# Layer 0 attention: turned outputs and shifts taken by ScalarE and GpSimd, and the causal mask of the second pass set by GpSimd on the probabilities

### Which function is being tuned?

```python
x = L0_attn_x
xn = _layernorm(x, axis=-1)
x = x + _L0_attn_ref(xn, ...) + _L0_ffn_ref(xn, ...)
xn = _layernorm(x, axis=-1)
x = x + _L1_attn_ref(xn, ...) + _L1_ffn_ref(xn, ...)

def _L0_attn_ref(x, Wq, Wk, Wv, Wo):
    HEADS = 16
    scale = d ** (-0.25)
    q = (x @ Wq).reshape(b, t, h, d) * scale
    k = (x @ Wk).reshape(b, t, h, d) * scale
    v = (x @ Wv).reshape(b, t, h, d)
    dot = jnp.einsum('bqhd,bkhd->bhqk', q, k)
    causal = jnp.tril(jnp.ones((t, t), dtype=bool))
    dot = jnp.where(causal[None, None], dot, -jnp.inf)
    attn = jax.nn.softmax(dot, axis=-1)
    out = jnp.einsum('bhqk,bkhd->bqhd', attn, v).reshape(b, t, h * d)
    return out @ Wo
```

### What does the change do?

The rows of ks that multiply the shift hold minus one, so the maxima go in without a sign change. VectorE keeps the 48 reductions, the late maximum and one reciprocal for each unit. GpSimd splits the maxima in three parts and divides the output. ScalarE copies the turned outputs and the turned shift out of PSUM, after both exponentials of the step that follows. TensorE waits for each bank on whoever holds it. The mask products are gone: GpSimd's selection sets the first 128 columns of the four heads' probabilities to zero where the key is later than the query, and the product with the values waits for it. GpSimd's clears and scatters are spread over the units, and the tables of the mask products are not built.

```diff
-            TWO_ONES = 0x3F803F80
+            MINUS_ONES = 0xBF80BF80
...
             class Uses:
 
 
...
+                def __init__(self, place, chunk, held):
+                    self.place, self.chunk, self.held = place, chunk, dict(held)
+
+                def bank(self):
+                    return BANKS[self.place % 3]
+
+                def take_chunk(self):
+                    bank = self.bank()
+                    self.place, self.chunk = self.place + 1, self.chunk + 1
+                    self.held[bank] = (bank_free, self.chunk)
+                    return bank
+
+                def take_turn(self, sem=None, count=None):
+                    bank = self.bank()
+                    self.place = self.place + 1
+                    self.held[bank] = (sem, count)
+                    return bank
...
+            def diagonal(s):
+                return STEPS[s][1] >= 4 * STEPS[s][0]
+
+            MASKS = sum(diagonal(s) for s in range(NS))
...
+                steps = Count(pool, shift_steps)
+
+                def make_shift(b, g):
+                    u = b * GROUPS + g
+                    m = maxima[:, g % 2].rearrange("x p a q -> x p (a q)")
+                    pool.wait_ge(max_set, u + 1)
+                    if u > 0:
+                        pool.wait_ge(shift_turned, u)
+                    steps.mark(pool.tensor_copy(shift[:, :, 0], m))
+                    steps.settle()
+                    steps.mark(pool.tensor_tensor(shift_rest[:], m, shift[:, :, 0], ALU.subtract))
+                    steps.settle()
+                    steps.mark(pool.tensor_copy(shift[:, :, 1], shift_rest[:]))
+                    steps.settle()
+                    pool.tensor_tensor(shift[:, :, 2], shift_rest[:], shift[:, :, 1], ALU.subtract)\
+                        .then_inc(shift_ready, 1)
+
+                def divide_output(b, g):
+                    u = b * GROUPS + g
+                    dst = ATT[:, b * BLK:(b + 1) * BLK, g * 32:(g + 1) * 32].rearrange("p q (h d) -> p q h d", h=GH)
+                    pool.wait_ge(sums_set, u + 1)
+                    pool.tensor_tensor(dst, turned[:, u % 2, :, :, 0:HD],
+                                       one_over[:, u % 2].unsqueeze(3).to_broadcast([P, BLK, GH, HD]), ALU.mult)\
+                        .then_inc(o_divided, 1)
+
+                def clear_future(u, s):
+                    own = probs[:, s % 2, :, 0:P]
+                    pool.wait_ge(exp_done, u * (2 * NS) + 2 * s + 4)
+                    pool.affine_select(own, own, [[0, GH], [1, P]], ALU.is_ge, 0.0, 0, -1).then_inc(masked_out, 1)
+
+                SCATTERS = (3, 2)
+                rows_left = [(k, n) for k in range(2) for n in range(NBLK)]
+                assert sum(SCATTERS) * (NU - 1) >= len(rows_left)
+
+                def scatter_some(count):
+                    for _ in range(min(count, len(rows_left))):
+                        k, n = rows_left.pop(0)
+                        scatter_rows(pool, 0, scattered, (k,), (n,))
 
                 set_rows(pool, (2, 3))
-                pool.wait_ge(shift_in, 32)
-                for piece in range(CLEARS):
-                    clear_slots(pool, 0, piece)
-                scatter_rows(pool, 0, scattered, (0,))
-                unit_done(0, 0)
-                scatter_rows(pool, 0, scattered, (1,), range(NBLK // 2))
-                unit_done(0, 1)
-                scatter_rows(pool, 0, scattered, (1,), range(NBLK // 2, NBLK))
-                for b in range(BATCH):
-                    unit_done(min(b, BATCH - 2), GROUPS - 1)
-                    clear_slots(pool, 1, b)
+                pool.wait_ge(rows_set, 2 * GROUPS)
+                make_shift(0, 0)
+                for u in range(NU):
+                    b, g = u // GROUPS, u % GROUPS
+                    for s in range(NS):
+                        if diagonal(s):
+                            clear_future(u, s)
+                        if s == NS // 3:
+                            if u > 0:
+                                scatter_some(SCATTERS[0])
+                            else:
+                                for piece in range(CLEARS // 2):
+                                    clear_slots(pool, 0, piece)
+                        if s == RETURN_STEP + 1:
+                            if u + 1 < NU:
+                                make_shift(*after(b, g, 1))
+                            if u > 0:
+                                divide_output(*before_unit(b, g))
+                                scatter_some(SCATTERS[1])
+                                if u >= NU // 2 and u % 2 == 0:
+                                    clear_slots(pool, 1, (u - NU // 2) // 2)
+                            else:
+                                for piece in range(CLEARS // 2, CLEARS):
+                                    clear_slots(pool, 0, piece)
+                divide_output(BATCH - 1, GROUPS - 1)
...
+                def free_bank(uses):
+                    if uses.bank() in uses.held:
+                        pe.wait_ge(*uses.held[uses.bank()])
+
                 def first_pass(uses, b, g, lo, hi):
 
                     for i in range(lo, hi):
                         p, a, qb, kt, w = CHUNKS[i]
-                        n, bank = uses.take()
-                        pe.wait_ge(bank_free, n + 1)
+                        free_bank(uses)
+                        bank = uses.take_chunk()
...
-                    diagonal = kb >= 4 * qt
-                    banks = [ps[:, 2 + 2 * (k % 2) + p, :] for p in range(2)]
                     for p in range(2):
                         rows = slice(p * HALF, p * HALF + ROWS + 3)
-                        m = pe.matmul(banks[p][:, 0:TILE - skip], ks[g][rows, pair, kb * P:(kb + 1) * P],
-                                      qs[g][rows, pair, qt * TILE + skip:(qt + 1) * TILE],
-                                      start=True, stop=not diagonal)
-                    if diagonal:
-                        for p in range(2):
-                            half = slice(p * HALF, (p + 1) * HALF)
-                            pe.matmul(banks[p][:, 0:HALF], half_ident[half, HALF:3 * HALF],
-                                      half_mask_k[half, HALF:P], start=False, stop=False)
-                        for p in range(2):
-                            half = slice(p * HALF, (p + 1) * HALF)
-                            m = pe.matmul(banks[p][:, 0:P], half_ident[half, 0:P], half_mask_k[half],
-                                          start=False, stop=True)
+                        m = pe.matmul(ps[:, 2 + 2 * (k % 2) + p, 0:TILE - skip], ks[g][rows, pair, kb * P:(kb + 1) * P],
+                                      qs[g][rows, pair, qt * TILE + skip:(qt + 1) * TILE], start=True, stop=True)
                     m.then_inc(score_ready, 1)
 
                 def values(b, g, s, part):
                     qt, kb = STEPS[s]
                     skip = max(0, kb - 4 * qt) * P
                     if part == 0:
-                        pe.wait_ge(exp_done, b * (2 * GROUPS * NS) + 2 * g * NS + 2 * s + 4)
...
+                def take_turned(b, g, qt, bank):
+                    u = b * GROUPS + g
+                    act.wait_ge(o_turned, 2 * u + qt + 2)
+                    act.wait_ge(o_divided, u + 1)
+                    act.activation(turned[:, g % 2, 4 * qt:4 * qt + 4],
+                                   ps[:, bank, :].rearrange("p (q h c) -> p q h c", q=4, h=GH)[:, :, :, 0:HD + 1],
+                                   ACT.Copy).then_inc(o_taken, 1)
+
+                def take_shift(b, g, bank):
+                    u = b * GROUPS + g
+                    act.wait_ge(shift_turned, u + 1)
+                    if not isinstance(u, int) or u > 0:
+                        act.wait_ge(shift_in, u * 32)
+                    act.activation(shift_t[:], ps[0:3 * GH * BLK, bank, :].bitcast(BF16)[:, 0:P], ACT.Copy)\
+                        .then_inc(shift_out, 1)
+
...
+                        if s == LAST_RETURN_STEP + 1 and has_last:
+                            take_turned(*before_unit(b, g), 1, bank)
                         if s == NS // 3:
                             take_output(b, g, 0)
+                        if s == RETURN_STEP + 1:
+                            take_turned(b, g, 0, bank)
+                        if s == SHIFT_STEP + 1 and has_next:
+                            take_shift(*after(b, g, 1), bank)
+                        if has_next if s < NS // 2 else has_after:
+                            for _ in range(cuts[s][PARTS] - cuts[s][0]):
+                                uses.take_chunk()
+                        if s == RETURN_STEP or s == LAST_RETURN_STEP and has_last or s == SHIFT_STEP and has_next:
+                            bank = uses.take_turn()
...
-                def make_shift(uses, cnt, b, g):
+                def late_maximum(uses, b, g):
...
+                    dve.wait_ge(bank_free, uses.chunk)
```

(104 more changed lines are left out.)

43 lines of the change are left out of this document (4 added, 39 removed).

### What did one profiled run look like?

The page is one execution under the profiler, slowest core; times in us unless marked ns, Lnnn a source line. Parts: engine busy times, 40 slices in busy tenths (PEclk is TensorE's granted clock), DMA queues, the critical chain, the costliest instruction groups (busy, mean ns, idle before and its releaser), DMA issues. The chain is left out here.

```text
span 1377.6 us, 27559 instructions
## 1 busy us (share of the span) xinstructions
PE 1131.6 (82%) x8316; PEld 711.2 (52%) x8316; DVE 809.9 (59%) x2418; ACT 627.7 (46%) x984; POOL 419.3 (30%) x477
## 2 busy tenths in 40 slices
PE   4858899989998999986999993666788699998655
PEld 3534234434333444335888872444566588887222
DVE  3647899978997988804777762674544211111255
ACT  0631266666665666673444441223344355554211
POOL 3001167400000000004444435750376122221773
PEclk9867699999999999997999995687899899999667
DMA  3674633232221124003555542331121144553122
GB/s 94 224 257 130 182 101 93 67 90 55 59 84 41 41 45 123 3 2 108 146 145 149 149 127 70 104 97 46 54 83 48 51 139 142 157 154 105 48 71 65
DMA packets 158006, 136.08 MB, mean 99 GB/s; under 512 B 21365, under 2 KB 136154, under 8 KB 157914
## 3 DMA queue, kind: packets, MB, share of 16 engines
q1 hardware_dynamic: 145140, 105.53, 26.2%
q0 software_dynamic: 11264, 28.85, 7.2%
q10 hardware_dynamic: 1510, 0.49, 0.2%
HBM read 74.52 MB, written 49.28 MB: 90 GB/s over the span
## 5 line engine op out<-in xcount | busy, mean ns | idle before, releaser
L990 ACT ACTIVATE probs<-ps 128x1024 f32<-128x1024 f32 (+3 forms) x384 | 290.8, 813 | 194.9 <-PE ps L899 141.4
L1017 DVE CUSTOM_DVE_ANT_0 masked<-ps,strip_q 128x384 bf16<-128x384 f32 (+3 forms) x512 | 232.8, 485 | 31.2 <-PE ps L862 27.1
L862 PE MATMUL ps<-ks,qs 48*128 48x512 bf16 (+3 forms) x768 | 231.8, 350 | 15.7 <-DVE maxima L1017 6.6
L1020 DVE TENSOR_REDUCE maxima<-ps 128x1 f32<-128x512 f32 x256 | 176.2, 688 | 23.3 <-PE ps L862 20.5
L915 PE MATMUL ps<-probs,vs 128*32 128x256 f32 (+3 forms) x2048 | 179.4, 426 | 0.3 <-ACT o_sb L980 0.3
L653 POOL DMA_INDIRECT x_slots<-XN,slot_of x128 | 125.4, 980 | 122.7 <-POOLq L192 63.5
L862 PEld LDWEIGHTS ps<-ks,qs 48*128 48x128 bf16 x768 | 64.1, 94 | 186.1 <-DVE maxima L1020 56.6
L889 PE MATMUL ps<-qs,ks 51*128 51x512 bf16 (+3 forms) x768 | 149.9, 337 | 12.4 <-ACT probs L990 6.5
L665 POOL DMA_INDIRECT picked<-y_slots,slot_of x128 | 131.2, 1025 | 71.8 <-issue 36.0
L645 POOL DMA_DIRECT2D x_slots<-zeros x8 | 12.0, 1668 | 278.8 <-PE ps L915 134.3
L1794 ACT ACTIVATE hid<-ps,vec 128x512 f32<-128x512 f32 x92 | 63.0, 688 | 73.3 <-PE ps L1157 73.0
(11 more groups left out here) (235 smaller groups left out, 1909.2 us busy)
## 6 DMA issues: line engine op xcount, KB each, us to landing
x_slots<-zeros POOLq DMA_DIRECT2D x8, 1472.0 KB, 12.7
xs<-x_slots SPq DMA_DIRECT2D x46, 256.0 KB
y_slots<-y SPq DMA_DIRECT2D x46, 256.0 KB, 3.1
u<-in_L_ffn_w_dram SPq DMA_DIRECT2D x46, 256.0 KB, 3.1
w<-in_L_ffn_w_dram SPq DMA_DIRECT2D x69, 128.0 KB, 2.6
v_padded<-vpad SPq DMA_DIRECT2D x8, 1024.0 KB
vs<-v_padded SPq DMA_DIRECT2D x16, 512.0 KB
qk_parts<-parts SPq DMA_DIRECT2D x48, 128.0 KB
```

The costliest lines, as they stand in the source:

```text
L862: pe.matmul(ps[:, bank, 0:w], qs[g][rows, a, qb * P:(qb + 1) * P], ks[g][rows, a, kt * TILE:kt * TILE + w], start=True, stop=True).then_in ...
L990: act.activation(probs[:, s % 2, 2 * pair:2 * pair + 2, 0:w], ps[:, 2 + 2 * (k % 2):4 + 2 * (k % 2), 0:w], ACT.Exp)\
L1017: dve.tensor_tensor_reduce(masked[:, BANKS.index(bank), 0:w], ps[:, bank, 0:w], strip_q[:, TILE - w:], 1.0, NEG, ALU.add, ALU.max, accum_o ...
L1020: dve.tensor_reduce(dst, ps[:, bank, 0:w], AX.X, ALU.max).then_inc(bank_free, 1)
```

### What were the times without the change?

| what | value |
|---|---|
| median of 3 runs | 1378.68 us (1377.7 to 1380.32) |
| the profiled execution, its time and its span | 1379.39 us, 1377.6 us |
| mask products, first to last start | 157.0 us to 616.5 us |
| whole program, busy | PE 1131.6, DVE 809.9, ACT 627.7, POOL 419.3 us |
| mask products, busy | L899 71.9 us x512, L895 67.7 us x512 |
| stretch 560 to 620 us | PE 52.53, DVE 24.26, ACT 43.31, POOL 0.00 us |

### Did it help?

Run time went up by 3.6%.

The changed kernel takes 1433.34 us (median of 4; 1420.1 to 1445.87) against 1379.5 us for the kernel before, a ratio of 1.0359 with a 95% interval of 1.0268 to 1.0451: slower. The profiled execution has a span of 1424.9 us against 1377.6 us, 47.3 us more. Comparisons leave out executions more than 1.5% above a kernel's fastest: one of the changed kernel's (1445.87 us), one of the kernel in which ScalarE takes the banks first (1419.66 us) and two of the kernel without jumps (1443.01 us and, the one whose profile is shown, 1441.23 us). The other three of the changed kernel lie 20 us apart, and in step with the clock: 1420.10 us at a mean granted clock of 0.889, 1426.89 us at 0.883, 1439.79 us at 0.871; the kernel before has 0.900 in its profile.

A forecast was written before the change was run, and what follows sets the result against it. The prediction took VectorE, 87% busy with bubbles, as the bound. Its terms, -1.9 - 1.3 + 0.5 + 1.2 = -1.5 us a unit, gave -24 us for 16 units: 1354 us, range 1328 to 1385.

The forecast's parts named there:

- what the held banks cost: Three turned PSUM banks stay taken until ScalarE's two exponentials are done: 0.4 us each, 1.2 us a unit lost.
- The gain on VectorE: Products, one reciprocal, shift copy and shift operations, with waits between, leave VectorE's queue: 1.9 us a unit won.
- The swap of the mask: TensorE's mask products go, GpSimd's selection comes: 1.3 us a unit won against 0.5 us lost.
- The selection: GpSimd's selection of 512 columns takes about 0.6 us, mostly hidden: 0.5 us a unit lost in narrow steps.
- The 1,024 products: Mask products and loads leave TensorE, 139.6 us busy but overlapped: 1.3 us of VectorE's 3.9 us idle a unit won.
- The way to slower that was named: Banks cost VectorE 1.5 us each, selection 1 us a unit; unevenness halves 2.3 to 1.2 us: about 1398 us, chance 0.20.

### Why was the prediction wrong?

It forecast 1354 us, 24 us faster, and the kernel became 54 us slower by the medians. The main cause is in two parts: PSUM banks that ScalarE gives back too late, and TensorE's clock, which stays at half its rate for long when the mask products are gone. Of the 47.3 us between the profiled executions, 23.3 us are units that are longer at full clock, and 24 us are added in the units that hold half-clock time.

Four kernels with the small operations moved, which differ only in who masks and in when ScalarE takes the banks, put a price on each part. With the mask products kept, late banks gave 1404.5 us and early ones 1378.8 us; with GpSimd's selection in their place, 1426.9 and 1404.1 us (medians of the executions that count). So the late banks cost 23 to 26 us, and the swap of the mask 22 to 25 us, of which 6 to 7 us are longer units at full clock; the rest goes with the clock.

**The step that failed by its size: what the held banks cost.** The prediction put 0.4 us on each of three turned banks, 1.2 us a unit, from two exponentials against 1.2 us of pending reductions. Its own terms give more: two exponentials of 1.02 us are 0.84 us above 1.2 us, at two of the three copies (at the third they take 0.60 us each), 1.7 us a unit. Moving ScalarE's three copies ahead of the exponentials, and nothing else, shortened a unit at full clock from 30.25 to 28.24 us; with the mask products kept, from 29.87 to 27.76. So it is 2.0 to 2.1 us. The estimate looked at VectorE's backlog alone. TensorE's queue is ordered: while its loads stood for the bank (3.1 us a unit) no scores behind the chunk went out, the next exponential started late, and the next bank was given back late too.

**The gain on VectorE was half of that forecast.** 1.9 us of small operations off the engine that was called the bound should give 1.9 us. With the banks taken early and the mask products kept, a unit went from 28.70 to 27.76 us: 0.94 us. Two units at full clock, first of the kernel before, then of that one (stretch; busy us of TensorE's products, its loads, VectorE, ScalarE, GpSimd; clock, DMA share, GB/s):

```profile
335.22:363.92 28.70, 27.28 (x300) 11.54 (x297) 25.84 (x91) 18.91 (x26) 0.00 (x0) 1.00 0.19 49
```

```profile
336.62:364.38 27.76, 26.70 (x300) 11.45 (x297) 24.61 (x83) 19.78 (x30) 6.44 (x10) 1.00 0.25 62
```

VectorE's busy time fell by 1.23 us, from 25.84 to 24.61, and not by 1.9. The prediction added up the durations of single operations and 0.15 us of waits; operations that follow each other overlap in part (in the changed kernel one of 0.17 us starts at 234.05 us and the next at 234.15 us), so their durations add up to more than the busy time, and the reciprocal that stays takes 0.35 us, not 0.25. The other 0.29 us became idle time of VectorE (2.86 to 3.15 us).

**The swap of the mask was forecast as a gain of 0.8 us a unit and is a loss of about 0.4.** The selection was forecast at 0.5 us a unit; it cost 0.93 (29.87 to 30.80 us with the products kept). The 1,024 products were forecast to give 1.3 us; they gave 0.55 (30.80 to 30.25). Their 139.6 us of busy time (the products alone; their loads, which the prediction counted into it, are 72.8 us more) is 8.7 us a unit, and nearly all of it was hidden. At full clock the terms are -0.94 for the small operations, +2.11 for the banks and +0.38 for the mask, 1.55 us a unit. They are steps of one chain of kernels (28.70, 27.76, 29.87, 30.25 us), so their sum is no check; with the mask moved alone the swap cost 0.39 and 0.52 us, which is one.

**The step that was missing: TensorE's clock.** The prediction had no term for it. In the kernel before the granted clock fell to 1.2 GHz for 6.8 us behind each jump of TensorE's loop; in the changed kernel for 37.5 us, and the two units there took 40.8 us in place of 30.0, 9.2 us each above the longer unit. All units that hold half-clock time together make 24 of the 47.3 us. That it goes with the mask products is shown from both sides. From the first exponential of the stage to the start of its last unit, the trace's record of the clock has 95 to 132 us of half clock in three kernels without the products (the changed one, the one with the mask moved alone, the one with early banks), and 20 to 60 us in the four that have them. With the mask moved alone and every small operation left on VectorE the kernel took 1432.8 us, and the clock dropped in nearly every unit. With the products kept beside the selection the stretches behind the jumps were 6.8 us again, and in the kernels with the products and no selection 3.4 to 6.8 us. What it isn't: not the idle time at the held banks, since with these gone the 37.5 us stayed; and not the 3 us stop at the jump, since with the loops written out the clock fell all the same, every 99 us.

"TensorE: Matmul & The Clock Gate" of the Trainium skill says, under "What's actually happening", that "the default state is throttled, and activity releases the throttle". The traces agree in direction: the kernels that give TensorE fewer products have more half-clock time. They also show TensorE busy, by the profile, for 0.95 to 1.00 of the time through 30 us at half clock, without the clock coming back.

**The way to slower that was named** had the selection at 1.0 us a unit, which is what it cost, and the banks at 1.5 us each, twice what they cost; it ended at 1398 us because it then took half of its 2.3 us a unit off for unevenness, for which it gave no row; the whole 2.3 us would have been 1415 us. It lacked the clock, and got a chance of 0.20 only, although the groups of the kernel before already showed 122 us of waits for banks ahead of TensorE's loads, in an ordered queue.

**What stays open.** The kernel with the products and the selection had two half-clock stretches of 20.5 us in other places, and at 1425.1 us it was no faster than the changed one beyond the noise, so the products don't explain every stretch. With every small operation still on VectorE the swap of the mask cost 54 us (1378.7 to 1432.8), with them moved 22 to 25 us; why isn't known. What it is in the products that keeps the clock was not taken apart. When the masks went to GpSimd, its clears and scatters moved too; the kernels with the small operations moved and the products kept have the moved ones and short stretches, which speaks against them.

### What carries over to other kernels?

A PSUM bank of a short ring should be emptied at once by whoever takes it over: copies of 0.3 us placed behind two exponentials cost 2.0 us a unit by their place alone, and placed ahead of them they made a unit at full clock shorter than before (28.24 us against 28.70). Products that look like pure cost on TensorE can be what its clock hangs on, as here: before they are taken away, look whether the granted clock in the profile falls anywhere, and compare units of equal clock before the mean time is explained. When small work is moved off an engine, count what its busy time loses and not the sum of the durations: here 1.23 us of busy time went, and 0.94 us of them were won. The best of these kernels, with both lessons heeded, took 1378.8 us, the same as before.

### What did the runs show of the hardware?

- The granted clock stayed at 0.50 for 37.5 us with TensorE busy for 9.5 to 10.0 us of each 10, and in the one profiled execution of the kernel without jumps five half-clock stretches began 99.0 us apart, to within 0.1 us.
- GpSimd's selection on 128x512 f32 took 637 ns (632 to 639), and with it beside VectorE the masked reductions took 485 ns before and after, the plain ones 689 in both. "SBUF — State Buffer" of the Trainium skill says, under "Who interferes with whom", that "A DVE instruction with at most one SBUF input, outside the 2-port perf modes, does not contend with GpSimd". These rows agree: the plain reductions read PSUM only, the masked ones PSUM and one SBUF tile.
- TensorE's jump back cost a stop of about 3 us, 3.03 us in the changed kernel and 2.71 us in the one before, in which it waited for nothing that the profile shows. With the loops written out there was no such stop.
